# A float32 token network with routed experts: experts in plain float32, the last token step in its own order, and the start and end of the token stage rearranged

**Profile.** One profiled execution on the slowest core, in us unless ns is written; L12 is line 12 of the kernel. 1 busy time (PEld: TensorE's weight loads), 2 busy tenths in 40 slices (PEclk: granted clock), 3 DMA queues, 4 the chain that ended last, 5 costly groups with the idle time before them and its releaser, 6 DMA issues. The chain is left out here.

```text
span 1087.1 us, 22491 instructions
## 1 busy us (share of the span) xinstructions
PE 946.5 (87%) x6538; PEld 560.3 (52%) x6539; DVE 798.2 (73%) x2086; ACT 570.0 (52%) x877; POOL 314.9 (29%) x448
## 2 busy tenths in 40 slices
PE   6699999989998999997469899999999956589993
PEld 4223333333333333332147788888888745468882
DVE  5788888878887888888254687687777574367674
ACT  4304777757775777668335556455546411344441
POOL 5401222222222222223223234324324221232224
PEclk9656999989998999999769999999999987699997
DMA  4510101011011011050410000000000001312210
GB/s 153 211 54 31 33 32 33 33 34 32 34 32 34 24 32 33 11 161 5 178 47 1 11 11 30 21 10 25 25 1 20 21 20 54 131 43 66 63 44 30
DMA packets 30681, 50.65 MB, mean 47 GB/s; under 512 B 7448, under 2 KB 20248, under 8 KB 30192
## 3 DMA queue, kind: packets, MB, share of 16 engines
q1 hardware_dynamic: 27760, 42.48, 11.9%
q0 software_dynamic: 2816, 6.84, 1.8%
HBM read 33.81 MB, written 15.23 MB: 45 GB/s over the span
## 5 line engine op out<-in xcount | busy, mean ns | idle before, releaser
L707 DVE TENSOR_REDUCE block_max<-ps_ring 128x1 f32<-128x512 f32 (+2 forms) x576 | 363.8, 684 | 50.8 <-PE ps_ring L580 47.3
L693 ACT ACTIVATE probs<-ps_score 128x1024 f32<-128x1024 f32 (+3 forms) x384 | 288.3, 814 | 185.1 <-PE ps_score L596 185.0
L580 PE MATMUL ps_ring<-k_rows,q_rows 51*128 51x128 bf16 (+2 forms) x1280 | 211.3, 281 | 2.5 <-DVE block_max L707 0.7
L561 POOL TENSOR_SCALAR_AFFINE_SELECT probs<-probs 128x256 f32<-128x256 f32 x256 | 104.9, 416 | 367.1 <-ACT probs L693 363.5
L580 PEld LDWEIGHTS ps_ring<-k_rows,q_rows 51*128 51x128 bf16 x1280 | 83.7, 98 | 169.5 <-DVE block_max L707 128.8
L596 PE MATMUL ps_score<-q_rows,k_rows 53*128 53x512 bf16 (+3 forms) x768 | 151.8, 337 | 18.4 <-ACT probs L693 10.9
L612 PE MATMUL ps_out<-probs,v_quad 128*16 128x512 f32 (+3 forms) x1536 | 164.4, 501 | 0.9 <-POOL probs L561 0.5
L1091 PE MATMUL ps_pair<-x_t,upper_parts 128*128 128x512 f32 x288 | 95.5, 421 | 4.6 <-DVE hid_b_whole L1315 2.0
L596 PEld LDWEIGHTS ps_score<-q_rows,k_rows 53*128 53x128 bf16 x768 | 50.6, 95 | 56.6 <-ACT probs L693 37.9
L1057 POOL TENSOR_TENSOR hid_b<-unsplit,hid_b 128x512 fp32r<-128x512 f32 x32 | 41.5, 1297 | 108.8 <-ACT hid_b L1227 108.8
L1091 PE MATMUL ps_hid<-hid_a,upper_parts 128*128 128x512 f32 x256 | 67.7, 414 | 3.6 <-ACT hid_a L1206 2.2
(11 more groups left out here) (181 smaller groups left out, 1466.9 us busy)
## 6 DMA issues: line engine op xcount, KB each, us to landing
qk_parts<-probs SPq DMA_DIRECT2D x8, 768.0 KB, 5.7
expert_rows<-slots SPq DMA_DIRECT2D x40, 128.5 KB, 2.1
sb_e<-in_e SPq DMA_DIRECT2D x2, 2048.0 KB, 10.7
q_rows<-qk_parts SPq DMA_DIRECT2D x32, 96.0 KB
k_rows<-qk_parts SPq DMA_DIRECT2D x32, 96.0 KB
q_rows<-qk_parts SPq DMA_DIRECT2D x32, 64.0 KB
k_rows<-qk_parts SPq DMA_DIRECT2D x32, 64.0 KB
q_rows<-shift SPq DMA_DIRECT2D x128, 2.0 KB
```

The source lines that it names most:

```text
L561: pool.affine_select(out=tile, in_=tile, compare_op=ALU.is_ge, fill=0.0, base=0, pattern=[[0, 2], [1, P]], channel_multiplier=-1).then_inc ...
L580: last = pe.matmul(ps_ring[:, bank, m * width:(m + 1) * width], rows.query(u, j, MAX_ROWS, slice(qb * P, (qb + 1) * P)), rows.key(u, j, MA ...
L693: act.activation(probs[:, s % (LAG + 1), 2 * pair:2 * pair + 2, span(s):GROUP], ps_score[:, 2 * pair:2 * pair + 2, span(s):GROUP], ACT.Exp ...
L707: dve.tensor_reduce(out, ps_ring[:, bank, :].rearrange("p (m k) -> p m k", k=width), axis=AX.X, op=ALU.max).then_inc(ring_free, 1)
```

**Old kernel.**

| what | us |
|---|---|
| device time, median of 3 runs (1091.43 to 1095.26) | 1091.95 |
| the profiled execution: device time | 1088.97 |
| the profiled execution: span of the profile | 1087.1 |
| last output of attention | 528.83 |
| first transpose of the token layers starts | 541.55 |
| load of the tables `e1`, `e2` (2 MB each) issued from | 529.84 |
| scan of the last group starts | 887.36 |
| last shared down product of the token layers starts | 912.23 |
| first row tile turned in the experts | 931.52 |
| in the tile of experts from 1058.06: six gate products and the turn of x take TensorE until about 1059.65, then the down product 1.06, the turns of the hidden rows 0.66 | |
| copies on ScalarE: 128x512 table 0.63, 128x128 x 0.27; gelu 0.60 | |
| starts of the last four output scatters | 1077.40, 1078.66, 1079.92, 1081.18 |
| TensorE busy and granted clock, 890 to 905 | 5.69 of 15, 0.51 |
| TensorE busy and granted clock, 1000 to 1040 | 38.93 of 40, 1.00 |

**Task.**

```python
x = layernorm(x + attention(x))         # 16 heads, ALiBi, causal
x = layernorm(x + ffn0(x))              # silu(x w1) * (x w2), two 512x512 gelu layers, w3
x = layernorm(x + (x + scan_layer(x)))  # h[t] = (1 - gate[t]) h[t-1] + gate[t] tanh(...)
x = layernorm(x + ffn1(x))

def ffn1(xf):
    shared = (gelu(xf @ w1s) * (xf @ w2s)) @ w3s
    idx = argmax(xf @ Wg)               # one of 8 experts for each token
    for e in range(8):
        y = (gelu(xf @ W1[e]) * (xf @ W2[e])) @ W3[e]     # 128 -> 512 -> 128
        final = final + where(idx == e, y, 0)
    return shared + final
```

**Patch.**

- Experts: the gate products are plain float32 matmuls, four of 128 columns for each of the two tables, with the table as the stationary side, so that the hidden values come out turned and the turns of the hidden rows are gone. The splitting of x and of the tables is gone; ScalarE copies the two tables of each tile to a fixed place. 39 tiles instead of 40.
- The last token step has a list of its own, `LAST_STEP`; the plan is made inside it, ahead of the last shared down product.
- The last group's rows go out in two halves: x and the number, then the sum. The experts' first eight row tiles are loaded in the same two halves.
- `e1` and `e2` are loaded after the first group's down product; `e3` goes into the place of the attention output once that has been read.
- The first tasks of group 0 on TensorE (two attention turns and a projection) stand ahead of the branch on the flag count. The block of padding rows is loaded behind the first rows.
- The last three tiles are normed as two and one, and scattered so.

```diff
-SLOT_TILES = TILES + EXPERTS
+SLOT_TILES = TILES + EXPERTS - 1
 SLOT_ROWS = EXPERTS * REGION + EXPERTS * P
-SLOT = 2 * DIM + 1
+HALF_SLOT = DIM + 1
+SLOT = 2 * HALF_SLOT
...
+LAST_STEP = (
+    ("down", 0, -1), ("clear", 0, -1), ("norm_down", 0, -1), ("norm_down", 1, -1), ("norm_down", 2, -1),
+    ("turn3", 0, -2), ("norm_down", 3, -1), ("norm_down", 4, -1), ("norm_down", 5, -1), ("norm_down", 6, -1),
+    ("gate_s", 0, -2), ("turn2", 0, -1), ("gate_s", 1, -2), ("scan_in", 0, -1), ("route", 0, -2),
+    ("scan_mid", 0, -1), ("gate_s", 2, -2), ("gate_s", 3, -2), ("scan_out", 0, -1), ("norm_scan", 0, -1),
+    ("norm_scan", 1, -1), ("norm_scan", 2, -1), ("norm_scan", 3, -1), ("norm_scan", 4, -1),
+    ("norm_scan", 5, -1), ("norm_scan", 6, -1), ("down_s", 0, -2), ("turn3", 0, -1), ("rank", 0, -2),
+    ("gate_s", 0, -1), ("gate_s", 1, -1), ("scatter", 0, -2), ("route", 0, -1), ("gate_s", 2, -1),
+    ("rank", 0, -1), ("gate_s", 3, -1), ("plan", 0, -1), ("place", 0, -1), ("down_s", 0, -1),
+)
...
+    def front(self):
+
+        return self.tasks.index(("turn1", 0, 2))
...
+        body(-1)
+        if only_front:
+            return
+        body(0)
         if links:
             links.loop(1, GROUPS // 2 - 1, body, TOKEN_LINKS)
         else:
             with eng.Fori(1, GROUPS // 2 - 1) as b:
                 body(b)
-        for b in (GROUPS // 2 - 1, GROUPS // 2):
-            body(b)
+        body(GROUPS // 2 - 1)
+        for stage, m, lag in LAST_STEP:
+            task(GROUPS // 2, lag, stage, m)
...
             load(0, 0)
-            for k, table in n.expert_w.items():
-                sp.dma_start(table[:, :, :], n.ins[k]).then_inc(n.experts_in, 16)
-
             sp.wait_ge(padding_set, 1)
             sp.dma_start(n.slots[EXPERTS * REGION:SLOT_ROWS, :].rearrange("(k p) c -> p k c", p=P),
                          padding).then_inc(spares_out, 16)
-            with sp.Fori(0, GROUPS // 2 - 1) as b:
+            for r in (1, 2):
+                load(0, r)
+            sp.wait_ge(tok_free, before(0, 0, "down") + 1)
+            for k, table in n.expert_w.items():
+                sp.dma_start(table[:, :, :], n.ins[k]).then_inc(n.experts_in, 16)
+            with sp.Fori(1, GROUPS // 2 - 1) as b:
                 for r in (1, 2):
                     load(b, r)
             load(GROUPS // 2 - 1, 1)
+            sp.wait_ge(attn_taken, GROUPS - 1)
+            sp.dma_start(n.attn[:, :, :], n.ins["e3"]).then_inc(n.e3_in, 16)
...
-            sp.wait_ge(padded, EXPERTS * 16)
...
+            def place():
+
+                pool.wait_ge(scattered, (GROUPS - 1) * SCATTER)
+                pool.wait_ge(scan_normed, GROUPS)
+                pool.wait_ge(last_numbered, 1)
+                wait_alone(pool, pool_passed, placed, GROUPS)
+                for k in range(GROUP_TILES):
+                    pool.indirect_dma_start(n.half_slots, bass.IndirectOffsetOnAxis(n.half_at[:, 0, k:k + 1], 0),
+                                            n.last_slots[:, k, 0:HALF_SLOT], None).then_inc(scattered, 16)
...
-            pe.matmul(ps_turn[:, 0:1], w["ones"][:, :], flag[:, 0:1], start=True, stop=True).then_inc(flags_summed, 1)
+            pe.matmul(ps_hid[:, 0, 0:1], w["ones"][:, :], flag[:, 0:1], start=True, stop=True).then_inc(flags_summed, 1)
+            uses.bodies(pe, task, absent, only_front=True)
             pe.wait_ge(flagged, 2)
             count = pe.value_load(flag_count[0:1, 0:1], min_val=0, max_val=P)
             with pe.If(count > 0):
                 lower_parts = True
-                uses.bodies(pe, task, absent)
+                uses.bodies(pe, task, absent, skip_front=True)
...
+                elif stage == "plan":
+                    plan(dve, link, n, ready)
...
@@ experts(nc, n), SyncE and GpSimd
+            sp.wait_ge(n.padded, EXPERTS * 16)
+            sp.wait_ge(n.scattered, GROUPS * SCATTER)
+            for part in (slice(0, HALF_SLOT), slice(HALF_SLOT, SLOT)):
+                if part.start:
+                    sp.wait_ge(sums_out, SCATTER)
+                for u in range(LOOP):
+                    row = sp.value_load(entry(n.row_of, u), min_val=0, max_val=SLOT_ROWS - P)
+                    sp.dma_start(rows[:, u, part], n.slots[bass.ds(row, P), part]).then_inc(rows_in[u] if part.start else x_in[u], 16)
...
+            for k in range(GROUP_TILES):
+                pool.indirect_dma_start(n.half_slots, bass.IndirectOffsetOnAxis(n.half_at[:, 1, k:k + 1], 0),
+                                        n.last_slots[:, k, HALF_SLOT:SLOT], None).then_inc(sums_out, 16)
...
+            scatter(FULL - 1, normal, out_ids, GROUP_TILES)
+            scatter(FULL, last_normal, ids[:, GROUP_TILES:LOOP], 2)
+            scatter(FULL + 1, last_normal[:, 2:3, :], ids[:, GROUP_TILES + 2:LOOP], 1)
...
@@ experts(nc, n), TensorE
-            def gate(u, j, e, side):
-
-                if known(j) and j < EXPERTS:
-                    pe.wait_ge(w_split[side], j + 1)
+            def gate(u, j, side):
+
                 if side == 0:
                     pe.wait_ge(x_copied, j + 1)
                     pe.wait_ge(hid_made, j + 1)
-                parts = ((0, 0), (0, 1), (1, 0))
-                for i, (of_x, of_w) in enumerate(parts):
-                    last = pe.matmul(ps_z[:, u % 2, side, :], x_t[:, u % 2, of_x, :],
-                                     gate_w[side][of_w][:, bass.ds(e, 1), :].rearrange("p o n -> p (o n)"),
-                                     start=i == 0, stop=i == len(parts) - 1)
+                pe.wait_ge(w_copied, 2 * j + side + 1)
+                for k in range(HT):
+                    last = pe.matmul(ps_z[:, u % 2, side, k * P:(k + 1) * P], gate_w[:, u % 2, side, k * P:(k + 1) * P],
+                                     x_t[:, u % 2, :], start=True, stop=True)
                 last.then_inc(z_made, 1)
 
-            def turn_hid(u, j):
+            def down(u, j, e):
+
                 pe.wait_ge(hid_made, FREE + j + 1)
-                pe.wait_ge(hid_copied, j + 1)
-                for k in range(HT):
-                    last = pe.transpose(ps_h[:, u % 2, k * P:(k + 1) * P], hid[:, u % 2, k * P:(k + 1) * P], eye[:, :])
-                last.then_inc(hid_turned, 1)
...
@@ experts(nc, n), ScalarE
+            def copy_w(u, j, side, e):
+                if not (known(j) and j < 2):
+                    act.wait_ge(z_made, 2 * (j - 2) + side + 1)
+                table = n.expert_w[("e1", "e2")[side]][:, bass.ds(e, 1), :].rearrange("p o n -> p (o n)")
+                act.activation(gate_w[:, u % 2, side, :], table, ACT.Copy).then_inc(w_copied, 1)
...
-                    copy_hid(u, j)
+                    if not beyond(j + 2):
+                        e = expert(j + 2)
+                        copy_w(u + 2, j + 2, 0, e)
                     if not beyond(j + 1):
                         gate(u + 1, j + 1)
                     if not beyond(j + 2):
                         copy_x(u + 2, j + 2)
-                    if known(j) and j + 2 < EXPERTS:
-                        split_weights(j + 2)
+                        copy_w(u + 2, j + 2, 1, e)
             loops(act, body)
...
@@ experts(nc, n), VectorE
-                dve.tensor_tensor(hid[:, u % 2, :], ps_z[:, u % 2, 1, :], gelu[:, u % 2, :], ALU.mult).then_inc(hid_made, 1)
+                    dve.wait_ge(y_made, j - 1)
+                dve.tensor_tensor(hid_t[:, u % 2, :], ps_z[:, u % 2, 1, :], gelu[:, u % 2, :], ALU.mult).then_inc(hid_made, 1)
...
+            def norm_last(number, first, count):
+
+                dve.wait_ge(y_added, LOOP + GROUP_TILES * FULL + first + count)
+                dve.wait_ge(normed, number)
+                dve.sem_inc(numbered, 1)
+                for m in range(NORM_PIECES):
+                    norm_piece(dve, links, m, y[:, GROUP_TILES + first:, :], stats, moments, rs, last_normal[:, first:, :], normed, count)
...
+                    if beyond(j + 1):
+                        norm_last(FULL, 0, 2)
...
-            for m in range(NORM_PIECES):
-                norm_part(2 * LOOPS - 1, 1, m)
+            norm_last(FULL + 1, 2, 1)
```

More of the change, by code:

```diff
@@ L143, in loop, with norm_piece @@
         self.done, self.earlier = start + per * (end - first), 0
-def norm_piece(dve, chain, m, y, st, mo, r, out, normed):
-    link, tiles = chain.link, range(GROUP_TILES)
-    var, root, t, half = r[:, 0, :], r[:, 1, :], r[:, 2, :], r[:, 3, :]
+def norm_piece(dve, chain, m, y, st, mo, r, out, normed, count=GROUP_TILES):
+    link, tiles = chain.link, range(count)
+    mo = mo[:, 0:count, :]
+    var, root, t, half = (r[:, k, 0:count] for k in range(4))
     if m == 1:
@@ L839, in table_switches, with norms_in_order @@
     found = [(stage, m, TABLE_OF[stage]) for stage, m, _ in TOKEN_STEP if stage in TABLE_OF]
-    return {(stage, m): after[2] for (stage, m, table), after in zip(found, found[1:] + found[:1]) if after[2] != table}
-def norms_before(b, r, of):
[L845 to L852, removed]
```

(52 more changed lines are left out.)

199 lines of the change are left out of this document (106 added, 93 removed).

**Forecast.** The prediction took the wait that ends last in each of four stretches as the bound. Its terms, -9 - 8 - 6 + 4 - 3 - 7 - 4 = -33 us, gave 1059 us, range 1046 to 1074.

**After the run.** The kernel now needs 4.0% less time.

The changed kernel took 1047.56 us, the median of 4 runs (1044.70 to 1056.54), where the kernel before took 1092.47 (1091.43 to 1095.26, 4 runs). The ratio is 0.9599, with a 95% interval of 0.9538 to 0.9660: 4% faster. The profiled execution took 1047.92 us; its span is 1046.2 us, 40.9 less than before.

What follows compares the result with a forecast made beforehand.

Steps and rivals of the forecast that it cites:

- the four places: Stretches the change touches: front of group 0, last token step and handover, experts, tail; in each it moves the last-ending wait.
- the later expert tiles: Experts: eight float32 products (1.91 us) replace six split products and four transposes (1.8 us), +0.1 us per tile, +4 us.
- the tail: End of kernel: one scatter after the last norm instead of four spaced 1.26 us, no hidden transposes, -4 us.
- front: Group 0: first transposes, projection and layer norm no longer wait for the flag branch, tables load later, -9 us.
- last step with the hand-over: Last token step: reordering takes 8 us off the chain to the last product; earlier plan and x half, another -6 us.
- the first tiles: Experts, tiles 0 to 6: splitting the tables vanishes, 4.6 us each becomes 3.1 with a cold start, -7 us.
- one tile fewer: Experts: one tile less to compute, -3 us.
- The other side: Experts: register load and weight copy make tiles 4.0 us, not 3.1; gives back 35 us, about 1094 us; slower 0.02.

**Why the prediction was right, and what was off.**

The forecast was 1059 us, range 1046 to 1074, by terms of -33 us; measured was 1047.56 us, and the two traces differ by 40.9. The direction was right, and time was saved in three of the four places. The sum was not right for its reasons. The largest saving of all, 14.75 us in the later expert tiles, was forecast as a small loss, and the 4 us of the tail did not come. Three terms were forecast too large by 2 to 5 us (front, last step with the hand-over, tail), the first tiles too small by 2.6, and the later tiles were off by almost 16. That 1047.56 lies inside the range, 1.6 us above its lower end, is in part luck: these errors happened to cancel in part, and the four runs reach from 1044.70 to 1056.54.

**The main cause of the measured outcome** is the new form of the experts' products. With these alone put into the kernel before, it took 1071.78 us instead of 1092.01, and the stretch from the first gate product to that of the last tile took 111.9 us instead of 132.2. That is half of all that the change gained. The rest is 6.8 us at the front of the token layers and 11.8 us from the last token step to the first expert tile, plus one tile fewer and small differences.

**The term that failed: the later expert tiles.** The forecast said that eight float32 products (1.91 us) in place of six split products and four turns (1.8 us) cost 0.1 us more per tile, +4 us in all, against -3 us for one tile fewer. Measured, from tile 7 on alone: -14.75 us, where the two terms together were +1 for all tiles. The interval from tile to tile fell from 3.16 to 2.79 us. Three things were read wrongly. The price of a float32 product of 128 columns was taken as 3.82/16 = 0.239 us, a duration that includes the end of the last one; start to start it is 0.89/4 = 0.223. The split products and turns were priced at their bare pace (six of 0.23 us and 0.42 for the turns); start to start, gates, turn of x and hidden turns took 1.59 + 0.42 = 2.01 us of a tile, where gates and turn of x now take 1.89, and the down product fell from 1.00 to 0.90 though nothing in it changed. That is the 0.22 us between 3.01 and 2.79. And 3.01 us was the best tile, not the mean: with TensorE idle for 4.86 of 101.21 us, 3.5 of it at the heads of the rounds of eight tiles (0.72, 1.06, 1.07 and 0.69 us), the mean was 3.16. Two register loads stand at each head; with them taken from there no stall of that length was left, but the loads cost more where they were put. The Trainium skill, "FP8 and Floating Point Precision", section TensorE Precision Notes, says that true FP32 takes four passes through the array. Four times 128 columns at 2.4 GHz would be 0.213 us, an estimate by that page; the measured 0.223 is near it.

**Why a mixed tile is slower** is argued only: in the kernel before, the first split product behind float32 work was followed by its neighbour after 0.31 us (1058.87 to 1059.18), the next ones after about 0.23; in the new tile every start follows evenly. No run changed only this mixture.

**The first tiles.** Splitting vanishes, -7 us: right in kind; -9.6 us from tile 0 to 7. With the products alone the same stretch took 22.66 us, with the full change 21.38. ScalarE's two copies per tile stayed hidden, as forecast: 55.83 us busy of 86.46.

**The last step and the hand-over**: the forecast took 8 us off the chain up to the last shared down product, and 6 off what follows it. Measured were -4.8 us (49.6 to 44.8) and -7.0 us (20.6 to 13.6), 11.8 together instead of 14. The step that was sized too large is the first: the scan's middle matmul moved ahead of the 3.82 us product, but it came only 3.1 us sooner after the last hidden activation (19.1 us instead of 22.2). The gain behind the last product comes from padding writes that begin 0.3 us after its start instead of 3.0 and rows that arrive 3.8 us sooner behind these writes. With the old order put back alone, the kernel took 1057.85 us instead of 1047.56; 1.6 of these 10.3 us are one group of matmuls that ran at a granted clock of 0.68 (5.37 us instead of 3.81). The reading was right that the end of this stretch is the chain that leads to the padding writes and the rows, not TensorE's sum of work: TensorE still idles 8.92 us before the first rows.

**The front**, -9 us: measured -6.8. The step that was too large is that the first layer norm's rows no longer wait for the branch: their turn stands behind it. The wait of 9.33 us did not vanish, it shrank to 5.29 and moved under a layer norm that covers 3.5 of it; 1.8 us are still paid. The order of TensorE and the place of the table load gave about half each: with the tables early the branch cost 8.87 us, with the tables late and the front behind it 6.00. The Trainium skill, "Runtime: NRT & Kernel Launch", section Instruction fetch mechanics, says that a taken branch whose target is not in the buffer has to fetch it by DMA before anything can go on. The traces agree: before and after the change, and in both of these runs, the wait holds a packet of 0.02 MB on an instruction queue, 2.6 to 4.0 us before the work goes on. The wait is longer where the DMA engines are fuller: 5.29 us at a busy share of 0.03, 6.00 at 0.55, 8.87 at 0.74 and 9.33 at 1.01, the last two beside the 4 MB of tables, and it is the time up to the packet that grows. That this packet is TensorE's own is argued; the profile does not name its engine.

**The other step that failed: the tail.** Forecast -4 us, since one scatter instead of four follows the last norm. Measured +0.8 us. What was wrong is that the last scatter waits for the last norm and little else. It follows six other scatters, 1.26 us apart, that could begin only when the group before was normed, and that group's rows had waited until the scatters of the group before it had landed (1.32 us at 1029.88). Norming the last three tiles together instead of two and one left the end where it was: 1047.76 us, and 7.60 us from the first to the last of seven scatters. With only the experts' products changed, and the old tail, the same stretch took 23.3 us where it had been 22.1; the changed kernel takes 22.9. So quicker tiles made the tail 1.2 us longer, and its own changes gave back only 0.4.

**The other side**, that a register load and fresh copies per tile cost 4.0 us a tile, did not come: the later tiles take 2.79 us. But loads can cost: with the two loads at the head of each round of the kernel before replaced by one more in each tile, right behind the short turns, the later tiles came every 3.5 to 3.8 us and the kernel took 1103 us, 11 more (one run).

**What to carry to other kernels.**

Price a stage by the mean interval from start to start, over many rounds, and not by a group's busy time or its best round: here 0.15 us of stalls per tile were worth 5 us. Where a split format needs a second operand layout, conversions and turns around it, sum the whole tile: gates and turn of x took 0.3 us more in plain float32 (1.89 against 1.59), and the tile still was 0.22 us shorter, because the hidden turns (0.42) went away and the down product took 0.10 less, before any stall is counted. Before shortening the last work item, look at the queue it joins: seven scatters at 1.26 us each hid all that was done for the last tile.

**What the runs showed of the hardware that was not expected.**

- A register load on TensorE cost by its place: behind 0.42 us of turns it left 0.2 to 0.5 us of idle in nearly every tile (1103 us against 1092), behind a down product of 0.90 us none (TensorE busy for 86.46 of 86.46 us), and ahead of the down product, behind three split products, none either.
- The load of the tables reached TensorE although it used none of it yet: its wait at the branch was 8.87 us beside the loads and 5.29 us without them, and a packet of 0.02 MB on an instruction queue came 6.2 us into the wait instead of 2.7.
- The same down product of four float32 matmuls took 1.00 us start to start between split products and float32 turns, and 0.90 us between float32 products.
